# Attention operands in two fp16 parts instead of three bf16 parts, heads in two partition halves, one register read per pass, and idle PSUM banks lent to the feed-forward

### What does this kernel compute?

```python
def ffn(x):                                   # x: tokens x 256
    probs = softmax(x @ gate_w.T)             # 2 experts
    sel = argmax(probs); top_w = probs[sel]
    h = silu(x @ w_gate[sel].T) * (x @ w_up[sel].T)      # 1024 wide
    return top_w * (h @ w_down[sel].T)

def attn(x):                                  # 16 heads of 16, S = 512, causal
    xn = rms_norm(x) * rms_w
    q, k, v = xn @ Wq, xn @ Wk, xn @ Wv
    probs = softmax(where(causal, q @ k.T / 16, -inf))
    return (probs @ v) @ Wo + x

x = x + 0.5 * ffn(layernorm(x))
x = x + attn(layernorm(x))
x = x + 0.5 * ffn(layernorm(x))
```

### Which lines change?

- Queries, keys and values become two fp16 parts each, with three products of parts in place of six: 48 rows a head in place of 96. Even heads lie on partitions 0 to 63, odd heads on 64 to 127, so `qt` and `kt` have half the columns. The third part, with its ScalarE cast and VectorE subtraction, goes.
- The attention weights are scaled by a power of two found at run time (a third `w_scale`); the exponential takes the inverse as its scale, and the row maxima, still three rows but fp16, are multiplied by a constant row of 2^15.
- The value operand has 33 columns in place of 49.
- One register read per pass (the count of tokens of the low expert) replaces one per middle slot; the offset of each slot is then worked out in registers.
- In passes 0, 1 and 11 every second unit uses the attention's score banks for gate and up. All eight batches have a buffer of x of their own.

```diff
-QPART = [0, 1, 2, 0, 1, 0]
-KPART = [0, 0, 0, 1, 1, 2]
+QPART = [0, 1, 0]
+KPART = [0, 0, 1]
-VW = 3 * HD + 1
+HEAD_AT = P // 2
+VW = 2 * HD + 1
-XBUFS = 6
-ONES_UNIT = 19
+XBUFS = B
+ONES_UNIT = 8
+SPARE = [u for u, (n, s, q) in enumerate(UNITS)
+         if q == 1 and n in (0, 1, len(PASSES) - 1) and (n, s) != (1, SLOTS[1] - 1)]
-SCALE_AT = [-50.5, 3.9]
+SCALE_AT = [-50.5, 3.9, 23]
...
+        def gate_bank(u):
+            return ps_s if u in SPARE else ps_g
+        def up_bank(u):
+            return ps_st if u in SPARE else ps_u
+        def bank_user(u):
+            same = [v for v in range(max(u - 2, 0), u) if (v in SPARE) == (u in SPARE)]
+            return same[-1] if same else None
+        def head(h, rows):
+            at = HEAD_AT * (h % 2)
+            return slice(at, at + rows), h // 2
...
# sync: loads of queries and keys, and of the row maxima
-                    for n in range(len(QPART)):
-                        rows = slice(HD * n, HD * n + HD)
+                    for hh in range(2):
+                        for n in range(len(QPART)):
+                            rows = slice(HEAD_AT * hh + HD * n, HEAD_AT * hh + HD * n + HD)
...
-                    sp.dma_start(qt[ROWS:ROWS + 3, heads].rearrange("r h t -> r (h t)"),
-                                 max_scratch[g].rearrange("(r n) s -> r (n s)", r=3)).then_inc(max_in, 16)
+                    for hh in range(2):
+                        at = HEAD_AT * hh + ROWS
+                        sp.dma_start(qt[at:at + MAX_ROWS, to, :], max_scratch[g].rearrange(
+                            "(r h two i) s -> two r h (i s)", r=MAX_ROWS, two=2, i=T)[hh]).then_inc(max_in, 16)
...
# gpsimd
-                    pool.memset(kt[ROWS:ROWS + 3].bitcast(F32), TWO_ONES).then_inc(ones_ready, 1)
-                    pool.wait_ge(ones_ready, 1)
+                    for n, at in enumerate((HEAD_AT // 2, HEAD_AT + HEAD_AT // 2)):
+                        pool.memset(kt[at:at + HEAD_AT // 2], MAX_SCALE).then_inc(ones_ready, 1)
+                        pool.wait_ge(ones_ready, n + 1)
...
# scalar
-                elif what == "proj_rest":
-                    ...
-                        act.activation(qk_parts[:, "qk".index(kind), 1, :], rest[:, m % 2, :],
-                                       ACT.Copy).then_inc(part2_done, 1)
-                    act.activation(p_f32[:, f % 3], ps_st[:], ACT.Exp, scale=-1.0)
+                    act.activation(p_f32[:, f % 3], ps_st[:], ACT.Exp, scale=s_scale[:])
...
# vector
+                    elif k == 2:
+                        dve.scalar_tensor_tensor(out=rms_abs[:], in0=rms_col[:], scalar=-1.0, in1=rms_col[:],
+                                                 op0=ALU.mult, op1=ALU.max)
+                        for kb in range(KB):
+                            w = GU_PIECES + DOWN_PIECES + kb
+                            dve.wait_ge(w_in[w], 16)
+                            ins = dve.tensor_reduce(wa_max[:, kb:kb + 1], stage[w][:, 0:WO], AX.X, ALU.max,
+                                                    apply_absolute_value=True)
...
-                        ins = dve.scalar_tensor_tensor(out=of_slot[p % 3][:, between], in0=edges[:, between],
-                                                       scalar=ps_m[0:1, T:T + 1], in1=strides[:, between],
-                                                       op0=ALU.is_ge, op1=ALU.mult)
+                        ins = dve.tensor_copy(low_count[p % 3][:], ps_m[0:1, T:T + 1])
...
-                elif what == "proj_rest":
-                    ...
-                        ins = dve.tensor_tensor(qk_parts[:, c, 2, :], rest[:, m % 2, :],
-                                                qk_parts[:, c, 1, :], ALU.subtract)
-                    ins.then_inc(part3_done, 1)
...
-                    dve.tensor_reduce(o_sum[:], ps_o[pair % 2][:, :, :, 0:3 * HD].rearrange("p h i (r d) -> p h i d r", r=3),
+                    dve.tensor_reduce(o_sum[:], ps_o[pair % 2][:, :, :, 0:2 * HD].rearrange("p h i (r d) -> p h i d r", r=2),
                                       AX.X, ALU.add)
...
# tensor
                 elif what == "flags":
                     n = st[1]
-                    for s in range(1, SLOTS[n] - 1):
-                        expert[n, s] = pe.value_load(of_slot[n % 3][0:1, s - 1:s], min_val=0, max_val=WE)
+                    count[n] = pe.value_load(low_count[n % 3][:], min_val=0, max_val=MAX_COUNT)
                 elif what in ("gate", "up"):
...
+                    if what == "gate" and kb == 0 and q == 0 and 0 < s < SLOTS[n] - 1:
+                        expert[n, s] = pe.snap((P * s + MAX_COUNT - count[n]) // MAX_COUNT * WE, min_val=0, max_val=WE)
...
-                        if u:
-                            pe.wait_ge(gated if what == "gate" else h_done, u)
+                        if bank_user(u) is not None:
+                            pe.wait_ge(gated if what == "gate" else h_done, bank_user(u) + 1)
+                        elif u == FIRST_LATE:
+                            pe.wait_ge(*((max_done, FILLS * PARTS) if what == "gate" else (exp_done, FILLS * PARTS)))
...
-                        pe.matmul(ps_s[:, at:at + keys], qt[0:ROWS, h, i * P:keys], kt[0:ROWS, h, 0:keys],
+                        rows, pair = head(h, ROWS)
+                        pe.matmul(ps_s[:, at:at + keys], qt[rows, pair, i * P:keys], kt[rows, pair, 0:keys],
                                   start=n == 0, stop=False, skip_group_check=True)
```

More of the change, by code:

```diff
@@ L35 @@
 PAIRS = HG // 2
+ATTN_EXP = 5
+MAX_SCALE = 2.0**15
 WQ, WK, WV, WO = 0, D, 2 * D, 3 * D
@@ L67 @@
 PLACES = MAX_SLOTS * P
-XBUFS = 6
+MAX_COUNT = 2**10
+XBUFS = B
 ROUTES = 4
-ONES_UNIT = 19
+ONES_UNIT = 8
+SPARE = [u for u, (n, s, q) in enumerate(UNITS)
+         if q == 1 and n in (0, 1, len(PASSES) - 1) and (n, s) != (1, SLOTS[1] - 1)]
+LAST_EARLY = max(u for u in SPARE if UNITS[u][0] < 2)
+FIRST_LATE = min(u for u in SPARE if UNITS[u][0] >= 2)
 S_FILLS = [[(0, 3, 0)], [(1, 3, 0)], [(0, 2, 0), (0, 0, 384)], [(1, 2, 0), (1, 0, 384)], [(0, 1, 0), (1, 1, 256)]]
@@ L102 @@
 PROJ_AT = [-30.7, -28.2, -25.7, -23.2, -20.7, -18.2]
-REST_LAG = 1.7
+STORE_LAG = 1.0
 QK_IN_AT = [-22, -16, -14, -14]
@@ L245, in macaron @@
         h_lo = sb("h_lo", [P, 2, S], BF16)
[L247 to L252, removed]
+        qt = sb("qt", [P, H // 2, S], F16)
+        kt = sb("kt", [P, H // 2, S], F16)
+        v_parts = [sb(f"v_parts{n}", [P, T, H, VW], F16) for n in range(2)]
+        area = sb("area", [P, 11 * S], F32)
         xn = area[:, 0:T * D].rearrange("p (i d) -> p i d", i=T)
[L254 to L257, removed]
+        qk_parts = area[:, 2 * S:4 * S].bitcast(F16).rearrange("p (c r n) -> p c r n", c=2, r=2)
+        p_f32 = area[:, 4 * S:7 * S].rearrange("p (r n) -> p r n", r=3)
+        p_f16 = area[:, 7 * S:11 * S].bitcast(F16).rearrange("p (k r n) -> p k r n", k=2, r=4)
         p_hi, p_lo = p_f16[:, 0], p_f16[:, 1]
@@ L302, in macaron @@
         coef = [sb(f"coef{n}", [P, T], F32) for n in range(ROUTES)]
-        edges = sb("edges", [1, MAX_SLOTS - 2], F32)
-        strides = sb("strides", [1, MAX_SLOTS - 2], F32)
-        of_slot = [sb(f"of_slot{n}", [1, MAX_SLOTS - 2], I32) for n in range(3)]
+        low_count = [sb(f"low_count{n}", [1, 1], I32) for n in range(3)]
         w_max = sb("w_max", [P, GU_PIECES + DOWN_PIECES], F32)
-        w_max1 = sb("w_max1", [P, 2], F32)
+        w_max1 = sb("w_max1", [P, 3], F32)
+        wa_max = sb("wa_max", [P, KB], F32)
+        rms_abs = sb("rms_abs", [P, KB], F32)
         w_top = sb("w_top", [1, 1], F32)
@@ L379, in macaron @@
                     raw.append(w[:, e, kb, :])
-                    stage.append(flat((qt, kt)[e][:, 4 * n:4 * n + 4, :].bitcast(F32)))
+                    if e == 0:
+                        stage.append(flat((qt, kt)[kind][:, 4 * kb:4 * kb + 4, :].bitcast(F32)))
+                    else:
+                        stage.append(flat(x_buf[(2, 5, 6, 7)[n]][:]))
                     split.append([w16[:, e * WE + w_at(kind, part, kb, 0):e * WE + w_at(kind, part, kb, FF)]
@@ L473, in _ @@
                     sp.dma_start(batch_view(out, b), x_of(b)[:]).then_inc(x_out[b], 16)
-                elif what == "proj_rest" and PROJ[st[2]][0] != "v":
+                elif what == "qk_store" and PROJ[st[2]][0] != "v":
                     b, m = st[1:]
@@ L486, in _ @@
                     if b == 0:
-                        sp.wait_ge(w_ready, PIECES)
+                        sp.wait_ge(ones_ready, 2)
                     else:
                         sp.wait_ge(st_done, FILLS * (p - GROUPS + 1))
-                    to = slice(HG * r, HG * r + HG)
+                    to = slice(PAIRS * r, PAIRS * r + PAIRS)
                     of = slice(HG * r - HH * g, HG * r - HH * g + HG)
-                    for n in range(len(QPART)):
-                        rows = slice(HD * n, HD * n + HD)
[L494 to L497, removed]
+                    for hh in range(2):
```

(97 more changed lines are left out.)

72 lines of the change are left out of this document (28 added, 44 removed).

### What does the profiler show before the change?

One profiled execution on the slowest core, in us unless ns is written; L12 is line 12 of the kernel. 1 busy time (PEld: TensorE's weight loads), 2 busy tenths in 40 slices (PEclk: granted clock), 3 DMA queues, 4 the chain that ended last, 5 costly groups with the idle time before them and its releaser, 6 DMA issues. The chain is left out here.

```text
span 1359.5 us, 39635 instructions
## 1 busy us (share of the span) xinstructions
PE 1111.2 (82%) x14564; PEld 953.6 (70%) x14564; DVE 953.2 (70%) x2040; ACT 711.7 (52%) x1331; POOL 527.2 (39%) x671
## 2 busy tenths in 40 slices
PE   0787779968799887888888889987879988788885
PEld 0676677757678776777677668876767877677774
DVE  6554547886688878877879777787677887665422
ACT  4434325655476565555556565665546665555321
POOL 3144443153432344443343623234433253433432
PEclk9899789998899899999898899998989999888998
DMA  9121332313131124122232231121321122311111
GB/s 316 48 67 36 98 94 62 98 34 90 54 91 47 33 73 106 37 68 84 68 84 60 77 102 50 34 76 48 100 60 60 54 61 61 76 45 41 48 45 44
DMA packets 115666, 96.17 MB, mean 71 GB/s; under 512 B 52288, under 2 KB 109376, under 8 KB 115488
## 3 DMA queue, kind: packets, MB, share of 16 engines
q1 hardware_dynamic: 98400, 66.88, 17.4%
q0 software_dynamic: 6144, 16.79, 4.1%
q10 hardware_dynamic: 10944, 9.97, 2.3%
HBM read 45.75 MB, written 37.88 MB: 62 GB/s over the span
## 5 line engine op out<-in xcount | busy, mean ns | idle before, releaser
L607 POOL TENSOR_TENSOR h_lo<-hid,h_hi 128x256 bf16<-128x256 f32 x304 | 219.1, 741 | 545.6 <-ACT h_hi L671 545.4
L747 ACT ACTIVATE area<-ps_st 128x512 f32<-128x512 f32 x320 | 190.5, 595 | 307.9 <-PE ps_st L1148 264.7
L1062 PE MATMUL ps_g<-x_t,w 128*128 128x128 f16 x1216 | 238.5, 229 | 38.7 <-issue 31.0
L943 DVE TENSOR_REDUCE row_min<-ps_s 128x1 f32<-128x512 f32 (+2 forms) x384 | 183.8, 506 | 98.2 <-PE ps_s L1128 90.7
L1064 PE MATMUL ps_g<-x_t,w 128*128 128x128 f16 x1216 | 238.2, 229 | 1.5 <-issue 1.5
L1063 PE MATMUL ps_g<-x_t,w 128*128 128x128 f16 x1216 | 237.3, 228 | 1.0 <-issue 1.0
L1064 PE MATMUL ps_u<-x_t,w 128*128 128x128 f16 x1216 | 235.4, 225 | 2.9 <-issue 2.8
L1062 PE MATMUL ps_u<-x_t,w 128*128 128x128 f16 x1216 | 235.8, 225 | 2.0 <-issue 1.6
L1063 PE MATMUL ps_u<-x_t,w 128*128 128x128 f16 x1216 | 233.8, 224 | 1.5 <-issue 1.5
L961 DVE TENSOR_TENSOR area<-area 128x512 f16<-128x512 f32 x256 | 194.4, 759 | 11.2 <-ACT area L748 11.1
L1126 PE MATMUL ps_s<-kt,qt 96*128 96x512 bf16 (+3 forms) x512 | 140.3, 312 | 66.7 <-DVE row_min L943 48.9
(11 more groups left out here) (149 smaller groups left out, 2615.9 us busy)
## 6 DMA issues: line engine op xcount, KB each, us to landing
qk_scratch<-area SPq DMA_DIRECT2D x32, 384.0 KB
qt<-qk_scratch SPq DMA_DIRECT2D x192, 64.0 KB
kt<-qk_scratch SPq DMA_DIRECT2D x192, 64.0 KB
y_sorted<-ys ACTq DMA_DIRECT2D x76, 128.0 KB, 1.7
x_buf<-x SPq DMA_DIRECT2D x8, 512.0 KB, 4.5
out<-x_buf SPq DMA_DIRECT2D x8, 512.0 KB, 2.9
x_sorted<-yt SPq DMA_DIRECT2D x18, 128.0 KB, 1.9
area<-w_down SPq DMA_DIRECT2D x4, 512.0 KB, 12.8
```

The costliest lines, as they stand in the source:

```text
L607: pool.tensor_tensor(h_lo[:, u % 2, c], hid[:, u % 2, c], h_hi[:, u % 2, c], ALU.subtract).then_inc(h_lo_done, 1)
L747: act.activation(p_f32[:, f % 3], ps_st[:], ACT.Exp, scale=-1.0)
L943: ins = dve.tensor_reduce(row_min[:, p % 2, h + hh, i:i + 1], ps_s[:, at:at + P * (i + 1)], AX.X, ALU.min)
L1062: pe.matmul(cols, w_hi, x_hi, start=kb == 0 and f == 0, stop=False, skip_group_check=True)
```

### How fast was the old version?

| | |
|---|---|
| profiled execution | 1361.31 us |
| its span in the trace | 1359.5 us |
| TensorE matmuls (PE) | 1111.2 us, 82%, x14564 |
| weight loads (PEld) | 953.6 us, 70% |
| VectorE (DVE) | 953.2 us, 70%, x2040 |
| ScalarE (ACT) | 711.7 us, 52%, x1331 |
| GpSimd (POOL) | 527.2 us, 39%, x671 |
| DMA, mean rate | 71 GB/s |
| granted TensorE clock, mean | 0.943 |

### Faster or slower?

New time over old: 1.078, so slower.

The changed kernel takes 1462.5 us (median of 10 runs, 1456.0 to 1467.2) against 1357.0 us before (10 runs, 1347.4 to 1365.1): 1.078 times the time, 95% interval 1.075 to 1.082. It is 105 us slower where 38 us less were forecast.

What follows compares the result with a forecast made beforehand. TensorE was taken to lead, busy 1111.2 of 1359.5 us, with time coming only out of its idle stretches. Sum: 1360.7 - 24 + 4 - 15 - 9 + 6, about 1322 us, range 1298 to 1346.

Steps and rivals of the forecast that it cites:

- the first sentence: TensorE leads, busy 1111.2 of 1359.5 us, its 14564 matmuls stay 14564; time can only come out of its idle stretches.
- The way to slower that was named: Half loads land later and slot arithmetic stalls TensorE at all 52 slot starts beyond the read; near 1375 us; slower 0.03.
- The register reads: Issue wait ahead of gate matmuls, 31.0 us: 12 of 52 reads stay, 24 us go, slot arithmetic returns 4.
- VectorE: Some 45 us less VectorE work; through TensorE's waits for row minima, 48.9 us, a third counts, 15 us gained.
- The output sums: On VectorE: by estimate a third of their 35.2 us goes, part of the 45 us.
- The spare banks: They work only in the stages without attention; by estimate 9 us gained.
- the third scale: Its round trip through TensorE, with two wide fills on GpSimd, costs by estimate 6 us.
- The value operand: Value matmuls with 33 columns for 49: counted as nothing; if columns held them, 18 us more would come.

### Why was the prediction wrong?

**The main cause.** The change cuts the contraction of the 1024 score matmuls from 96 and 99 rows to 48 and 51, and each of them stands next to matmuls of 128 rows. Every step between the two kinds holds TensorE about 0.10 us longer than the columns do: a score matmul of 512 columns was followed by its mask 0.32 us later instead of 0.22, and one behind a mask started 0.16 us after it instead of 0.06. With 2048 steps TensorE was busy 1291.8 us where it had been busy 1111.2, and the kernel took 1462.5 us instead of 1357.0. Four runs, beside which the kernel before took 1352.7 us, bear this out. Placing the two score matmuls of a fill side by side, which leaves 1280 steps, brought 1404.9 us and 73.4 us less of TensorE's time. Contracting 66 and 69 rows, the added ones zeros in the queries, with the rest of the change kept but for the partition halves, brought 1334.4 us. The kernel before with 48 rows in the first pass alone took 1401.1 us, and with 80 rows 1353.1 us; there all loads, types and partitions stayed as they were.

The Trainium skill, page "TensorEngine Tiling (Array Packing)", section "Key Properties" under "Tiling Modes", states: "Mode switching requires drain". The same page, section "Available Configurations", lists a mode of 64 rows beside that of 128. The kernels ask for no mode and no trace names one; if a matmul takes the smaller mode where its rows fit, the traces agree, at 0.10 us a switch: 66, 69 and 80 rows were free beside 128, while 48 and 51 paid. Between 51 and 66 rows nothing was run.

**The step that failed** was the first sentence: that TensorE is busy 1111.2 us, that its matmuls stay 14564, and that the time can come only out of its idle stretches. The number did stay (14566), the busy time did not. It took the number of matmuls and their columns for TensorE's time, and never asked what the row count, the very thing the change halves, does between neighbours. No term for it stood in the sum, so an error of 180.6 us of busy time went in ahead of everything else. The trace before could not have priced it from the scores, as those ran at 96 and 99 rows with 0.06 us to the mask after 128 columns. But a row count halved on TensorE's path, with no row at hand to price it, should have widened the range and stood among the ways to slower. The way to slower that was named, late loads and arithmetic at the slots up to 1375 us, did not happen: no wait of TensorE for loads of queries or keys appears, and the issue waits at the gate matmuls fell.

**The register reads** were sized right, for a slightly wrong reason. Forecast: of 31.0 us of issue waits ahead of the gate matmuls, 24 go, and 4 come back as arithmetic. Measured: 8.5 us are left in one wait, which had 8.5 us before as well and lies at the first gate matmul of the kernel (at 34 us), not at a read. The other 11 waits, 22.5 us together, all went; ten of them stood directly behind the register reads. The one read that remains in each pass has no wait of that kind. At 66 rows, with TensorE faster, 9.5 us were left, 21.5 less.

**VectorE** was forecast to turn 45 us less of work into 15 us. Its waits for the row minima were 62.0 us before (48.9 and 13.1 in two groups). In the changed kernel they are 35.7 us, but there TensorE itself is slower. The run at 66 rows gives the clean number, 49.5 us (38.7 and 10.8): 12.5 us gained. The output sums fell from 550 to 416 ns each, 8.6 us in all, where a third of 35.2 had been taken.

**The spare banks** were given 9 us. In the kernel before all waits of gate and up matmuls for their banks came to 4.5 us (4.3 and 0.2), so this term promised twice what there was to win. Afterwards 0.3 us are left. On the other side the third scale cost 3.8 us of TensorE's waits (2.3 and 1.5). The waits for the low parts of the hidden values went from 3.8 to 9.0 us, of which 3.1 us stand in the one wait behind the two fills: together some 7 us where 6 were estimated.

**The value operand** of 33 columns for 49 brought nothing, as forecast: eight value matmuls span 0.35 us after the change and 0.36 us before it, and start 25 ns apart in both.

**What the forecast left out on ScalarE:** the exponentials went from 595 to 686 ns and from 592 to 679, 320 of each, since their scale became an operand in memory in place of a constant; ScalarE's busy time rose by 34 us in spite of 48 casts less. TensorE's waits for them went from 19.8 to 24.6 us in the run at 66 rows.

**The other parts together.** The run at 66 rows has the change without its row steps. Between its trace and that of the kernel before, TensorE's idle time fell by 20.8 us (248.3 to 227.5) and its busy time by 7.8. The terms above name 16.6 us of the idle time: 21.5 at the gate matmuls, 12.5 at the row minima and 4.5 at the banks, less 3.8 for the third scale, 13.3 for the low parts of the hidden values (10.2 of them in one wait behind this kernel's four fills) and 4.8 for the exponentials. The rest is not assigned. By the medians the run is 18.3 us faster than the kernel before (1352.7 to 1334.4). Without the two additional fills, which cost about 7 us (10.2 less 3.1), it would by estimate be 25 us faster, where 38 were forecast for the whole change. So the forecast of 1322 us was wrong for the kernel and, by this estimate, some 13 us too hopeful for the parts that it did price.

### What carries over to other kernels?

Before you shorten a contraction, look at its neighbours on TensorE: here a matmul of 48 rows between matmuls of 128 rows paid 0.10 us on either side, more than the 0.06 us that a matmul of 128 columns takes, and with zero rows added up to 66 TensorE's busy time was back at 1103.4 us from 1291.8. Where short ones are wanted, put them side by side; putting the two of a fill next to each other was worth some 56 us here with no other edit. Judge such a change by the distance from start to start in the timeline and not by the mean of a group, which stayed at 312 and 313 ns.

### What did the runs show of the hardware?

A matmul of 48 rows beside one of 128 rows cost TensorE 0.10 us at the step, and one of 66 or 80 rows nothing. The step cost did not depend on the columns (0.10 us more at 128, 256 and 512 columns), the type (bf16 beside bf16, or fp16 beside bf16), or the partition half (the kernel before, at 48 rows, uses the lower one alone).

An activation of 128 x 512 from PSUM with a constant scale took 595 ns, and with the scale as an operand in memory 686 ns:

```profile
L747 ACT ACTIVATE area<-ps_st 128x512 f32<-128x512 f32 x320 | 190.5, 595 | 307.9 <-PE ps_st L1148 264.7
```

```profile
L775 ACT ACTIVATE area<-ps_st,s_scale 128x512 f32<-128x512 f32 x320 | 219.6, 686 | 400.1 <-PE ps_st L1189 364.0
L776 ACT ACTIVATE area<-ps_st,s_scale 128x512 f16<-128x512 f32 x320 | 217.4, 679 | 0.0
```

The tanh of the hidden values had its scale in memory in both kernels and took 688 and 687 ns. The Trainium skill, page "ScalarE: Activation LUTs", section "What ACT_TABLE_LOAD costs", states that each operand given by a pointer adds about 93 ns; the traces agree, at 91.

A fill on GpSimd of 4096 words took 3.50 us on 32 partitions and on 3 alike (3507 ns before, on 3).
